# Both edge rankings in one phase, and the last two weighted sums in one walk with carried half sums

## What was changed

`rank_edges` takes both orders in one phase. The first order's slots are made eight columns at a time, and GpSimd scatters each eight as they come. Ties are counted tile by tile in one VectorE instruction, without a mask on GpSimd. The running count is kept in two accumulators of TensorE and copied by ScalarE, where VectorE added it up before. VectorE makes the second order's one-hot matrices between the first order's steps.

`ChainedSums` replaces the first pass and the reload in both last sums. There is one walk over the tiles: VectorE scales tile t and makes its selection matrix, TensorE makes the sums in two halves of 256 columns and a product for the weights, and ScalarE copies row 0 of each into row 0 of the next tile. In the last layer GpSimd's scatter follows the gathers by seven tiles instead of eight.

```diff
-def rank_edges(nc, s, order, ranked=None):
+def rank_edges(nc, s, orders):
...
+            def ties(o, k, first, last):
+                for t in range(first, last):
...
+                    nc.vector.scalar_tensor_tensor(junk[:, b, :], k.krow_f[:, bass.ts(t, EC)], o.pay[:, t, o.key:o.key + 1],
+                                                   s.earlier[0:EC, 0:EC], ALU.is_equal, ALU.mult, k.tie[:, t:t + 1]).then_inc(junked, 1)
...
+            digits(first, k0)
+            for c in range(2 * PARTS):
+                onehot_part(k0, c)
+            turned_onehot(k0)
+            pays(first)
+            bases(k0)
+            digits(second, k1)
+            for g in range(GROUPS):
+                ties(first, k0, g * G, g * G + G)
+                look_sum(k0, g)
+                if g % 2 == 1:
+                    slots(first, k0, (g - 1) * G, g * G + G)
+                if g < 2 * PARTS:
+                    onehot_part(k1, g)
+                else:
+                    if g == 2 * PARTS:
+                        turned_onehot(k1)
+                        pays(second)
+            bases(k1)
+            for g in range(GROUPS):
+                ties(second, k1, g * G, g * G + G)
+                look_sum(k1, g)
+            slots(second, k1, 0, ET)
...
+            places(k0)
+            places(k1)
...
         @f.block.scalar
...
+                for t in range(ET):
+                    act.wait_ge(k.counted, t + 1)
+                    if t >= 4:
+                        act.wait_ge(k.looked, t - 3)
+                    nc.scalar.activation(k.table[:, t % 4, :], k.acc[t % 2], ACT.Copy).then_inc(k.table_ready, 1)
...
         @f.block.gpsimd
         def _(pool):
-            if scatter:
-                scatter.columns(pool, 0, ET // 2)
...
-            nc.gpsimd.tensor_tensor(same3, same3, s.earlier[0:EC, 0:EC].unsqueeze(1).to_broadcast(cube), ALU.mult).then_inc(masked, 1)
-            if scatter:
-                scatter.columns(pool, ET // 2, ET)
-                scatter.landed(pool)
+            pool.wait_ge(by_key[first.key].prefilled, 16)
+            for c in range(ET // BATCH):
+                pool.wait_ge(by_key[first.key].slots_ready, c + 1)
+                scatter.columns(pool, c * BATCH, c * BATCH + BATCH)
+            scatter.landed(pool)
...
+class ChainedSums:
...
+    def carry(self, act, t):
+
+        r, before = t.slot(4), t.back(1)
+        act.wait_ge(self.v_done, t.m + 1)
+        for h in range(2):
+            act.wait_ge(self.summed[h], t.m)
+            self.nc.scalar.activation(self.v[0:1, r, self.half(h)], self.sum_half(before, h)[0:1, :], ACT.Copy).then_inc(self.carried[h], 1)
+        act.wait_ge(self.summed_z, t.m)
+        self.nc.scalar.activation(self.weights[0:1, bass.ts(t.m, H)], self.ps_z[before.slot(2)][0:1, 0:H], ACT.Copy).then_inc(self.carried_z, 1)
+
+    def sums(self, pe, t, divided, inverted):
+
+        r, first = t.slot(4), t.known() and t.m == 0
+        pe.wait_ge(self.sel_ready, t.m + 1)
+        pe.wait_ge(self.v_done, t.m + 1)
+        if t.reuses(2):
+            pe.wait_ge(divided[0], divided[1](t.m - 1))
+        for h in range(2):
+            if not first:
+                pe.wait_ge(self.carried[h], t.m)
+            pe.matmul(self.sum_half(t, h), self.sel[:, r, :], self.v[:, r, self.half(h)], start=True, stop=True).then_inc(self.summed[h], 1)
+        if not first:
+            pe.wait_ge(self.carried_z, t.m)
+        if t.reuses(2):
+            pe.wait_ge(inverted[0], inverted[1](t.m - 1))
+        pe.matmul(self.ps_z[t.slot(2)][:, 0:H], self.sel[:, r, :], self.weights[:, bass.ts(t.m, H)], start=True, stop=True).then_inc(self.summed_z, 1)
...
 def weighted_rows(nc, s, order, name, values, weights, table, out):
...
-            tiles(dve, ET, 0, first_pass)
-            dve.wait_ge(setup, 16)
-
-            def second_pass(t):
+            def step(t):
                 t2, t3, t4 = (t.back(k) for k in (2, 3, 4))
+                if t.exists(ET):
+                    sums.scale(dve, t)
+                    if t.known() and t.m == 0:
+                        dve.wait_ge(sums.keys_loaded, 16)
+                    sums.select(dve, t)
                 if t2.exists(ET):
-                    dve.wait_ge(summed, t2.m + 1)
-                    nc.vector.reciprocal(rz[:, t2.slot(4), :], ps_z[t2.slot(2)][:, 0:H]).then_inc(rz_done, 1)
+                    dve.wait_ge(sums.summed_z, t2.m + 1)
...
```

More of the change, by code:

```diff
@@ L186, in _ @@
             sp.wait_ge(loaded, 16)
-def rank_edges(nc, s, order, ranked=None):
[L193 to L197, removed]
+def rank_edges(nc, s, orders):
+    G, PARTS, BATCH = 4, 4, 8
+    first, second = orders
+    with phase(nc, "rank") as f:
         raw = f.sb("raw", [EC, 3, ET], I32)
         weight = f.sb("weight", [EC, ET])
[L200 to L230, removed]
-        picked = f.sem("picked")
-        chain = f.sem("chain")
@@ new lines, in rank_edges @@
+        junk = f.sb("junk", [EC, 2, EC])
+        loads = f.sem("loads")
+        chain, junked = f.sem("chain"), f.sem("junked")
+        scatter = Scatter(nc, f, first)
+        by_key = {}
+        GROUPS = ET // G
+        look = [f.psum(f"look{b}", [EC, 512]) for b in range(4)]
+        picked = f.sem("picked")
+        for o in orders:
+            k = Names()
+            by_key[o.key] = k
+            n = "sd"[o.key]
+            k.krow = f.sb(f"krow{n}", [P, E], I32)
+            k.onehot_t = f.sb(f"onehot_t{n}", [P, E])
+            k.krow_f = f.sb(f"krow_f{n}", [EC, E])
+            k.hi_onehot, k.lo_onehot = f.sb(f"hi_onehot{n}", [EC, ET * P], BF16), f.sb(f"lo_onehot{n}", [EC, ET * P], BF16)
+            k.digit, k.digit_f = f.sb(f"digit{n}", [EC, 2, ET], I32), f.sb(f"digit_f{n}", [EC, 2, ET])
+            k.scan, k.end, k.base = (f.sb(f"{m}{n}", [P, P]) for m in ("scan", "end", "base"))
+            k.rowbase = f.sb(f"rowbase{n}", [P, 1])
+            k.table = f.sb(f"table{n}", [P, 4, P])
+            k.prod = f.sb(f"prod{n}", [EC, 2, G * P])
+            k.rank, k.tie, k.tmp = f.sb(f"rank{n}", [EC, ET]), f.sb(f"tie{n}", [EC, ET]), f.sb(f"tmp{n}", [P, 3, P])
+            banks = [f.psum(f"acc{n}{b}", [P, 512]) for b in range(2)]
+            k.acc = [bank[:, 0:P] for bank in banks]
+            k.total, k.small, k.place = banks[0][:, P:2 * P], banks[1][:, P:P + 1], banks[1][:, 2 * P:3 * P]
+            k.group0 = GROUPS * len(by_key) - GROUPS
+            k.krow_loaded, k.krow_copied, k.prefilled, k.cols_ready, k.total_ready, k.scanned = (
+                f.sem(m + n) for m in ("krow_loaded", "krow_copied", "prefilled", "cols_ready", "total_ready", "scanned"))
+            k.rowbase_ready, k.base_ready, k.onehot_t_ready, k.table_ready, k.counted, k.looked = (
+                f.sem(m + n) for m in ("rowbase_ready", "base_ready", "onehot_t_ready", "table_ready", "counted", "looked"))
+            k.summed, k.places_ready, k.places_turned, k.slots_ready = (
+                f.sem(m + n) for m in ("summed", "places_ready", "places_turned", "slots_ready"))
@@ L239, in _ @@
             sp.dma_start(weight[:], s.inputs["weight_col"]).then_inc(loads, 16)
[L240 to L252, removed]
+            for o in orders:
+                k = by_key[o.key]
+                sp.dma_start(k.krow[:], s.inputs["dst_flat" if o.key == DST else "src_flat"].partition_broadcast(P)).then_inc(k.krow_loaded, 16)
+            for o in orders:
+                k = by_key[o.key]
+                sp.dma_start(o.table, s.inputs["table_default"]).then_inc(k.prefilled, 16)
+            for o in orders:
+                sp.wait_ge(by_key[o.key].prefilled, 16)
         @f.block.vector
@@ L270, in slot_of @@
                 link(nc.vector.tensor_tensor(out, rank_ap, b, ALU.add))
-            dve.wait_ge(loads, 64)
[L274 to L290, removed]
@@ L299, in _ @@
[L299 to L330, removed]
@@ new lines, in onehot_part @@
+            def onehot_part(k, c):
+                g, first = c // PARTS, c % PARTS * (ET // PARTS)
+                onehot = (k.hi_onehot, k.lo_onehot)[g]
+                wide = [EC, ET // PARTS, P]
+                nc.vector.tensor_tensor(
+                    onehot[:].rearrange("p (t j) -> p t j", j=P)[:, first:first + ET // PARTS, :], s.iota[0:EC, :].unsqueeze(1).to_broadcast(wide),
+                    k.digit_f[:, g, first:first + ET // PARTS].unsqueeze(2).to_broadcast(wide), ALU.is_equal).then_inc(k.cols_ready, 1)
@@ new lines, in turned_onehot, with bases @@
+            def turned_onehot(k):
+                dve.wait_ge(k.krow_loaded, 16)
+                dve.wait_ge(k.krow_copied, 1)
+                link(nc.vector.tensor_scalar(k.krow[:], k.krow[:], 7, None, ALU.logical_shift_right))
+                nc.vector.tensor_scalar(k.onehot_t[:], k.krow[:], s.part, None, ALU.is_equal).then_inc(k.onehot_t_ready, 1)
+            def bases(k):
+                dve.wait_ge(k.total_ready, 1)
```

(233 more changed lines are left out.)

165 lines of the change are left out of this document (32 added, 133 removed).

## What the kernel has to compute

```python
def layer2(x, src, dst, edge_type, edge_weight):       # graph attention, third layer
    h = (x @ W.T).reshape(n, 8, 64)
    ...
    e = jnp.exp(e - e_max[dst])
    e_sum = jnp.zeros((n, 8)).at[dst].add(e)
    msg = h[src] * (e / (e_sum[dst] + 1e-10))[:, :, None]
    out = jnp.zeros((n, 8, 64)).at[dst].add(msg).reshape(n, 512)
    ...
def layer3(x, src, dest):                              # last layer
    ...
    alpha = e / denom[src]
    return jax.ops.segment_sum(alpha[:, :, None] * v[dest], src, num_segments=n)
x = layernorm(x + layer0(x)); x = layernorm(x + layer1(x))
x = layernorm(x + layer2(x)); x = layernorm(x + layer3(x))
```

## The kernel as it stood

| What | Before |
|---|---|
| Time, median of 3 runs | 2757.35 us (2755.85 to 2763.14) |
| The profiled execution's own time | 2762.96 us |
| Its span, as the profile sees it | 2761.2 us |
| Busy share of the span: TensorE, VectorE, ScalarE, GpSimd | 82%, 62%, 40%, 44% |
| Mean granted TensorE clock | 0.907 |

### One profiled run, no edit

How to read it: one execution, slowest core, us unless ns; L and a number is a source line. 1 busy time by engine, 2 the same in 40 slices (tenths; PEclk the granted TensorE clock), 3 DMA queues, 4 the chain that set the end, 5 groups by cost and what they waited for, 6 DMA issues and landing times. The chain is left out here.

```text
span 2761.2 us, 41638 instructions
## 1 busy us (share of the span) xinstructions
PE 2262.3 (82%) x10820; PEld 1688.1 (61%) x10820; DVE 1712.2 (62%) x4489; ACT 1110.5 (40%) x2277; POOL 1221.9 (44%) x1032
## 2 busy tenths in 40 slices
PE   4309978999799996996999859978676499999775
PEld 3306756887688884774777658844222178888432
DVE  7837857999322223553799835567799833222577
ACT  0002326988322221332799823310377632222123
POOL 1754514676454452002788635400689622221146
PEclk7659988999899997998999979989899899999877
DMA  1133426886655554114699643313799831221135
GB/s 48 41 91 119 125 80 215 246 246 197 202 176 170 178 171 143 50 61 154 183 267 265 191 141 104 107 54 113 249 358 365 310 107 53 61 58 56 71 102 174
DMA packets 213515, 421.14 MB, mean 153 GB/s; under 512 B 47775, under 2 KB 49537, under 8 KB 212661
## 3 DMA queue, kind: packets, MB, share of 16 engines
q1 hardware_dynamic: 157748, 275.46, 29.6%
q0 software_dynamic: 55680, 144.72, 18.6%
HBM read 284.52 MB, written 148.49 MB: 157 GB/s over the span
## 5 line engine op out<-in xcount | busy, mean ns | idle before, releaser
L584 POOL DMA_INDIRECT qkv_xo<-x_d,other_idx x80 | 75.8, 947 | 444.7 <-PE qkv_ps_tk L573 416.6
L1364 DVE TENSOR_TENSOR qkv_prod<-qkv_ps_k,qkv_q 128x512 f32<-128x512 f32 x80 | 55.3, 691 | 313.2 <-PE qkv_ps_k L566 313.2
L1855 POOL DMA_INDIRECT ffn_x<-edge_out_d,place x80 | 125.1, 1564 | 245.3 <-DMA ffn_x<-x_d 231.8
L1404 ACT ACTIVATE values<-qkv_ps_v 128x512 f32 (+1 forms) x80 | 47.8, 597 | 392.9 <-PE qkv_ps_v L566 392.9
L584 POOL DMA_INDIRECT res_g<-edge_out_d,place x80 | 105.3, 1317 | 169.3 <-DMA res_shift<-in_gat_b 153.9
L1353 DVE TENSOR_TENSOR qkv_x_o_lo<-qkv_ps_to,qkv_x_o_hi 128x512 fp32r<-128x512 f32 x80 | 55.3, 691 | 179.5 <-ACT qkv_x_o_hi L1392 179.3
L1592 PE MATMUL res_ps_y<-res_x,packed 128*128 128x512 f32 x160 | 92.3, 660 | 81.8 <-DMA res_x<-x_d 41.2
L398 POOL DMA_INDIRECT table_d<-pay,slot x80 | 114.0, 1425 | 66.2 <-issue 66.2
L1649 POOL TENSOR_TENSOR sage_y<-sage_x,sage_half 128x512 f32<-128x512 f32 x80 | 103.7, 1297 | 86.9 <-ACT sage_z L638 66.8
L883 ACT ACTIVATE agg_hi<-agg_ps_t 128x512 fp32r<-128x512 f32 x80 | 47.9, 598 | 227.6 <-PE agg_ps_t L573 227.6
L566 PE MATMUL agg_ps_o<-agg_w_hi,agg_hi 128*128 128x512 f32 x320 | 133.3, 416 | 0.6 <-DVE agg_lo L842 0.6
(11 more groups left out here) (339 smaller groups left out, 7271.3 us busy)
## 6 DMA issues: line engine op xcount, KB each, us to landing
edge_out_d<-agg_o SPq DMA_DIRECT2D x80, 256.0 KB, 2.0
sage_x<-in_x SPq DMA_DIRECT2D x80, 256.0 KB, 3.3
x_d<-sage_z SPq DMA_DIRECT2D x80, 256.0 KB
qkv_nodes<-x_d SPq DMA_DIRECT2D x80, 256.0 KB, 3.2
xb_d<-qkv_nodes SPq DMA_DIRECT2D x80, 256.0 KB, 2.7
ffn_x<-x_d SPq DMA_DIRECT2D x80, 256.0 KB, 4.7
ffn_xb<-xb_d SPq DMA_DIRECT2D x80, 256.0 KB, 3.7
x_d<-ffn_z SPq DMA_DIRECT2D x80, 256.0 KB, 4.3
```

What stands on the lines that cost most here:

```text
L584: nc.gpsimd.indirect_dma_start(out=out, out_offset=None, in_=table, in_offset=bass.IndirectOffsetOnAxis(ap=idx[:, t.m:t.m + 1], axis=0)).t ...
L1364: nc.vector.tensor_tensor(prod[:, b, :], ps_k[:], q[:, b, :], ALU.mult).then_inc(k_read, 1)
L1404: nc.scalar.activation(values[:, bass.ts(t.m, D)], ps_v[:], ACT.Copy).then_inc(v_read, 1)
L1855: nc.gpsimd.indirect_dma_start(out=x[:, r, :], out_offset=None, in_=s.edge_out, in_offset=bass.IndirectOffsetOnAxis(ap=order.place[:, t.m: ...
```

## Expected

It took three stretches as bound differently: the ranking by GpSimd's scatters and mask, the third layer's walk by VectorE plus carry waits, the last layer's by VectorE. Savings of 40 + 15 + 28 = 83 us gave 2674 us, range 2642 to 2710.

## Timing with the edit

Change in run time: -3.5%.

The changed kernel takes 2662.32 us (median of 4 runs, 2660.44 to 2665.73) against 2759.47 us for the kernel before (4 runs). The ratio is 0.9651 (0.9638 to 0.9664), 97 us less. The forecast was 2674 us, in a range of 2642 to 2710 us.

What follows compares the result with a forecast made beforehand.

Steps and rivals of the forecast that it cites:

- GpSimd's column train and mask: Second ranking: 91.8 us with VectorE busy only 58.74, as GpSimd sends 40 columns with VectorE's tie mask queued between.
- the joint phase ends near 133 us: Ranking: both orders ranked in one phase, ending near 133 us instead of 173.8, 40 us saved.
- overlap on VectorE, TensorE and GpSimd: Ranking: without the mask and with an early scatter the two rankings run together on three engines; within the 40 us.
- The third layer's walk: Third layer's sums: one walk replaces passes of 53.6 and 50.0 us; 2.2 us a tile, 88 us, 15 us saved.
- The last layer's walk: Last layer's sums: one walk replaces passes of 53 and 96 us; VectorE needs about 117, taken as 121, 28 saved.
- The rival: Both walks: half-sum chain does not overlap, 4.3 us a tile, 172 us a walk, about 2808 us; chance of slower 0.03.
- a pair of products: Sums' walks, in the slower case: two products at the lower clock take 2.07 us, part of 4.3 us a tile.

## Review

### Why the kernel is faster, and where the prediction missed

The main cause is that GpSimd's 40 scatters of the first order, which ended the ranking before, start earlier, meet less work that holds them up, and no longer end it: the new ranking alone makes the kernel 59.5 us faster, and the single walks alone 43.0 us. In the kernel before, the scatters could start only at 83.5 us, when the first ranking was over, and took until 170.9 us. Of those 87.4 us, 59.6 are 40 columns at 1.49 us, 9.9 the tie mask in their middle, and 18.0 four columns of 5.10 to 6.29 us, each beside wide VectorE instructions (their sum less four times 1.19 us). In the changed kernel they start at 39.0 us and are done at 107.8 us, before VectorE has the second order's slots at 110.2 us.

A run separates the two halves of this. With the first order's slots made in one go, the scatters behind the whole first ranking, and all else as changed, they still end the phase, at 137.4 us: 36.4 us are gained without the early start. There the train starts at 74.6 us instead of 83.5 us, takes 59.8 us, and meets neither mask nor wide work. Scattering eight columns at a time brings the other 19.0 us of the phase; the whole kernel shows a step of about that size, 2684.73 against 2662.32 us.

The scatters were not all of it. VectorE's own part of the rankings ended at 152.7 us and now ends at 116.8 us; had it stayed, the phase could have become only some 21 us shorter, an estimate from its wait of 21.03 us for the train. The traces show two of the reasons: VectorE added up the running count in 22.3 us, where ScalarE now copies it, and one VectorE instruction was held for 8.83 us beside GpSimd's mask. What each is worth is not shown, as no run changed one of them alone.

The prediction, point by point:

- That GpSimd's column train and mask ended the old ranking, and that dropping the mask and starting early would gain, was right. The term that was mis-sized is the phase's end: "the joint phase ends near 133 us", 40 us saved. It ends at 118.4 us, 55.4 us saved. The 133 was an estimate without a sum over VectorE's second loop. That loop takes 28 us, and the scatters held up beside VectorE were short: 2.0 us beside a compare of 1.48 us, where the old kernel's wide instructions, up to 5.5 us long, had each made a scatter take 5.1 to 6.3 us. Only one column took 5.46 us.
- That the two rankings "overlap on VectorE, TensorE and GpSimd" was put as part of the gain. On VectorE it is worth nothing: with the second order's preparation moved behind the first order's loop the kernel takes 2661.59 us, as against 2662.32. VectorE was the limit in that loop, busy for 49.3 of 54 us.
- The third layer's walk was put at 88 us, 2.2 us a tile, 15 us saved. It takes 78 us, 1.95 us a tile, bound by VectorE. But 9.8 us pass ahead of it, most of them the wait of 7.8 us for the keys, which the first pass had hidden. The two misses nearly cancel, by luck, and 16.6 us are saved.
- The last layer's walk was put at 121 us, 28 us saved. It takes 116 us, with VectorE busy for 98%, behind a wait of 9.0 us for the same kind of load, which the prediction had not counted; 24.0 us are saved. Loading the first eight tiles' keys ahead gives 8.4 us back over both walks.
- The rival, a chain of carries that does not overlap, came from pricing a tile at 4.3 us. (The 2.07 us that it called a pair of products are one product of 512 columns in two records; the two halves take as much at the lower clock.) In the change it does overlap: while ScalarE copies one half, TensorE computes the other, and TensorE then waits for VectorE's division, not for the copy. With one whole product a tile the chain does bind, at 2.87 us a tile in the third layer, and costs 38 us; that is far below 4.3 us. In the last layer VectorE needs 2.9 us a tile anyway, and the whole product costs 0.9 us. The clock was granted 0.54 in the change's last walk, near the lower level, and TensorE still waited for VectorE's division; so a higher clock would probably have gained little there.

### What to carry to other kernels

Look for the train of small indirect transfers that ends a phase, and ask when its first item could start: slots made in pieces hid 19 us of it. A pass that is folded into the next one may have hidden a load behind it; look for what the new first instruction waits for. Interleaving two pieces of work on an engine that was busy for 91% of the time gained nothing here, but splitting a carried row in two lets the copy of one half run under the product of the other.

### What the runs showed of the hardware

A scatter that GpSimd issues is held up by wide VectorE work beside it. Alone a column takes 1.19 us; beside a single compare of 5.5 us, which reads two operands from SBUF, 5.10 us in the kernel before; beside such compares of 1.42 us one behind another 2.50 us; beside two instructions with one operand of 2.75 and 2.82 us 5.92 us, about their sum. So cutting wide work into short pieces shortened the hold-up in one case, and two pieces in a row did not let the scatter through in the other. In the kernel before, a scatter of 6.29 us ended 1.07 us after the compare beside which it had begun, with the next compare already running; the one of 5.92 us ended 0.35 us after the second of its two instructions. VectorE is held up as well: an instruction that takes 0.29 us took 8.83 us beside GpSimd's mask of 9.86 us.

The Trainium skill, in the page "SBUF — State Buffer", section "SBUF: two separate sides", says that VectorE and GpSimd share one pair of ports as an exclusive lock. By it, a VectorE instruction in a two-port mode, or one with two inputs in SBUF against a GpSimd instruction that reads SBUF, and a GpSimd instruction block each other, and whichever starts first keeps the pair to its end. The trace agrees with its 5.10 us against 1.19 us beside a compare with two inputs, and with 8.83 us against 0.29 us the other way round; which mode the instructions with one operand ran in is not shown.

The granted clock was 0.90 in the third layer's walk with TensorE busy for 56.2 of 78 us, and 0.50 with whole products and TensorE busy for 79.75 of 102 us; the products take twice as long at the lower level. Both walks begin at 0.50. In the change TensorE goes into the second tile without a wait, and the clock is 1.00 from 1794 us. With whole products it waits 0.61 us for the copied row from the second tile on, and the clock stays at 0.50. So the wait for the copy was there before the two clocks differed. That the wait keeps the clock down is not shown, and neither is what whole products would cost at the higher level: no run held it there with them.
